# Where a store queue takes up the output mix, and when ScalarE makes its last neighbour copy, in a convolution phase on one core

### What does this kernel compute?

```python
# layer 0
h = relu(einsum('bchw,oc->bohw', x, pw1_w) + pw1_b)
sel = (h * mask)[:, :128]                      # mask: from the means of h
for i, (ksz, base) in enumerate([(3, dw3), (5, dw5), (7, dw7)]):
    w = base[:k][None] * (1.0 + scale) + shift # scale, shift per image
    outs.append(dw_conv(sel, w, ksz))
out = einsum('bchw,oc->bohw', concatenate(outs), sel_pw) + pw_b + x
# layer 1, x is the output of layer 0
f = fftshift(fft2(einsum('bchw,mc->bmhw', x, w_in)))
x_enh = ifft2(ifftshift(f * gain)).real        # gain: from a histogram of |f|
return x + einsum('bmhw,cm->bchw', x_enh, w_out)
```

### What does the change do?

SyncE issues a group's first two convolution stores, then the mix's store and loads of the group before, then the other two convolution stores. The first group of the phase has no mix between, and the mix of the last group comes at the end. ScalarE makes the fourth neighbour copy of each block after the second eviction of the block's last group (behind `high_taps`) and ahead of the last two evictions; the other three stay where they were.

```diff
-            def conv_group(n, j, g):
-                for s in range(4):
+            def conv_group(n, j, g, slots):
+                for s in slots:
                     sp.wait_ge(conv_out, n * P + j * 16 + (4 * g + s + 1 + CR))
...
             def phase_c(n, mix):
                 if mix:
                     start_mix(n, True)
-                with sp.Fori(0, J4 - 1) as j:
+                def groups(j, g, before):
+
+                    conv_group(n, j, g, (0, 1))
+                    if mix and before:
+                        mix_group(n, j if g else j - 1, (g + 3) % 4, before > 1)
+                    conv_group(n, j, g, (2, 3))
+
+                for g in range(4):
+                    groups(0, g, 2 if g else 0)
+                with sp.Fori(1, J4 - 1) as j:
                     for g in range(4):
-                        conv_group(n, j, g)
-                        if mix:
-                            mix_group(n, j, g, True)
+                        groups(j, g, 2)
                 for g in range(4):
-                    conv_group(n, J4 - 1, g)
-                    if mix:
-                        mix_group(n, J4 - 1, g, False)
+                    groups(J4 - 1, g, 1 if g else 2)
                     if g == 1:
...
+                if mix:
+                    mix_group(n, J4 - 1, 3, False)
...
                         if s == 1 and (more or i == 0 or g < 2):
                             high_taps(n, jj * 8 + (i * 4 + g + 2), g % 2)
-                    if more or i == 0:
-                        side_piece(jj * 2 + (i + 1), 1 - i, g)
+                        if s == (3 if g < 3 else 1) and (more or i == 0):
+                            side_piece(jj * 2 + (i + 1), 1 - i, g)
```

### Where does the old version spend its time?

The page is one execution under the profiler, slowest core; times in us unless marked ns, Lnnn a source line. Parts: engine busy times, 40 slices in busy tenths (PEclk is TensorE's granted clock), DMA queues, the critical chain, the costliest instruction groups (busy, mean ns, idle before and its releaser), DMA issues.

```text
span 4763.8 us, 104735 instructions
## 1 busy us (share of the span) xinstructions
PE 4127.5 (87%) x31008; PEld 2895.1 (61%) x31008; DVE 2859.5 (60%) x5691; ACT 2560.2 (54%) x4265; POOL 1471.2 (31%) x1416
## 2 busy tenths in 40 slices
PE   7789978899788997889978999789997899878973
PEld 4676657666566655666557565665656656566650
DVE  5772479624785257942679427793368823787233
ACT  5674556545565455654656436564466644665520
POOL 1335213351143502344024440334303252123520
PEclk9899989999899998999989999899998999988985
DMA  5369639995499945998569984699747997489948
GB/s 164 118 191 336 232 109 315 321 327 189 136 308 322 329 165 158 317 326 294 168 189 312 324 295 141 212 313 325 268 143 235 308 333 250 128 266 305 337 158 295
DMA packets 869368, 1186.30 MB, mean 249 GB/s; under 512 B 122622, under 2 KB 519343, under 8 KB 869072
## 3 DMA queue, kind: packets, MB, share of 16 engines
q1 hardware_dynamic: 819920, 1144.61, 72.5%
q0 software_dynamic: 49152, 37.87, 3.9%
HBM read 666.27 MB, written 478.15 MB: 240 GB/s over the span
## 4 chain that ended last, share of the span: by engine, by line
PE 55%; DVE 17%; issue 10%; DMA 9%; SPq 4%; ACT 4%; DVEq 1%; ACTq 0%
PE ps L1309 21%; PE ps L1319 9%; DMA conv_out<-work 7%; PE ps L1256 6%; PE ps L1168 5%; DVE work L865 4%; PE ps L1152 3%; DVE yst L890 2%; DVE work L870 2%; ACT side L568 2%; DVE work L716 2%; PE ps L1157 2%; PE ps L1175 2%; PE ps L1164 1%; SPq L320 1%
## 5 line engine op out<-in xcount | busy, mean ns | idle before, releaser
L1256 PE MATMUL ps<-work,arena 128*128 128x384 f16 x3072 | 1067.3, 347 | 119.7 <-DVE work L870 85.7
L922 DVE SCALAR_TENSOR_TENSOR yst<-ps,xr 128x512 f32<-128x512 f32 x512 | 329.9, 686 | 1052.5 <-PE ps L1309 1027.9
L1256 PE MATMUL ps<-work,side 128*128 128x224 f16 x3072 | 824.8, 269 | 91.3 <-ACT side L568 91.3
L471 POOL DMA_DIRECT2D ends<-arena x384 | 209.6, 548 | 2124.1 <-DVE arena L725 1213.6
L1309 PE MATMUL ps<-work,pwh 128*128 128x512 f16 x3072 | 754.6, 382 | 64.8 <-issue 64.8
L595 ACT COPY work<-ps 128x384 f32<-128x384 f32 x1024 | 482.2, 488 | 581.9 <-PE ps L1256 327.8
L1256 PE MATMUL ps<-work,ends 128*128 128x192 f16 x3072 | 780.7, 254 | 0.0
L865 DVE TENSOR_TENSOR work<-work,k_mask 128x2304 f16<-128x2304 f16 x512 | 692.3, 1352 | 4.9 <-PE ps L1256 1.3
L1256 PEld LDWEIGHTS ps<-work,arena 128*128 (+1 forms) x3072 | 445.7, 145 | 244.2 <-issue 216.6
L506 POOL TENSOR_TENSOR work<-work 128x1536 f16<-128x1536 f32 x128 | 396.9, 3100 | 635.3 <-ACT work L620 635.3
L1309 PEld LDWEIGHTS ps<-work,pwh 128*128 128x128 f16 x3072 | 303.6, 104 | 376.6 <-issue 76.3
(11 more groups left out here) (197 smaller groups left out, 6435.2 us busy)
## 6 DMA issues: line engine op xcount, KB each, us to landing
xr<-in_x SPq DMA_DIRECT2D x512, 512.0 KB, 7.3
conv_out<-work SPq DMA_DIRECT2D x1024, 192.0 KB, 4.3
block_out<-yst SPq DMA_DIRECT2D x256, 512.0 KB, 5.9
xr<-block_out SPq DMA_DIRECT2D x256, 512.0 KB, 5.7
out<-yst SPq DMA_DIRECT2D x256, 512.0 KB, 4.4
arena<-conv_out SPq DMA_DIRECT2D x128, 768.0 KB, 8.2
work<-conv_out SPq DMA_DIRECT2D x120, 768.0 KB, 8.0
work<-in_onehot SPq DMA_DIRECT2D x40, 585.0 KB, 4.7
```

Of the source, the lines that this page charges most:

```text
L922: ins = V.scalar_tensor_tensor(out=yst[g][:, h, :], in0=ps[2 * g + h][:, :], scalar=1.0 / (PW1_SCALE * PW_SCALE), in1=xr[s][:, h, :], op0= ...
L1256: return T.matmul(out, lhs, rhs, start=start, stop=stop, skip_group_check=True)
```

### What were the times without the change?

| | before |
|---|---|
| median of three runs | 4768.18 us |
| profiled execution, its own time / its span | 4765.58 / 4763.8 us |
| PE busy | 4127.5 us (87%) |
| DVE busy | 2859.5 us (60%) |
| ACT busy | 2560.2 us (54%) |
| stores of the convolution, L369 | 1024, median 4.3 us to landing |
| stores of the mix, L333 | 256, median 4.4 us to landing |
| loads of xr for the mix, L326 | 256, median 5.7 us to landing |
| neighbour copies, L568 | 256, mean 1794 ns |

### Did it help?

The kernel needs nearly the same time, 0.17% less.

| | before | after |
|---|---|---|
| median, us (14 runs each) | 4767.14 | 4756.61 |
| ratio, with 95% interval | | 0.9983 (0.9975 to 0.9991) |
| profiled execution: own time / span | 4765.58 / 4763.8 | 4754.21 / 4752.4 |
| phase C of the first image, us | 173.5 | 165.8 |
| phase C of the other seven, mean, us | 216.5 | 216.1 |

The kernel is 10.5 us (0.17%) faster, clear of the measurement's uncertainty. The time lies in the forecast range, but the gain is 0.44 of the 24 us forecast, and under the 0.2% above which the largest chance lay. Phase C is measured in the trace from VectorE's write of `pwl` to the end of the last eviction. Of the gain, 7.7 us are in the first image, whose phase C has no mix; the other seven gained 0.4 us each on average, where the images of one run differ by 3 us or more among themselves.

What follows compares the result with a forecast made beforehand. The prediction took VectorE to bound phase C, with the DMA share capping gains at 42 us. Early copy 25 us plus queue order 7 us made 32, cut to about 24 us: 4744 us, range 4716 to 4770.

Steps and rivals of the forecast that it cites:

- 24 us forecast: Whole kernel: 25 us from the early copy plus 7 us from the queue order, 32, cut to about 24 us.
- the largest chance: Whole kernel: faster by over 0.2%, chance 0.63.
- the slot waits become harmless once they stand behind the split: ScalarE in phase C: slot waits move from first to third slot, where it has slack; about 1 us per image, 7 us.
- the copy's gain in all 56 block starts: Block starts, 7 in each of 8 images: TensorE's wait shrinks 0.9 us each, 50 us at most; VectorE gets about 25.
- The way to the other side: Mixed groups: late third and fourth stores make ScalarE delay TensorE 0.15 us more in each of 224; about 4790 us; slower, 0.13.
- the DMA share as a cap: Mixed images: the DMA share of 0.97 caps the gain at some 3% of about 200 us, 6 us each, 42 in all.
- VectorE sets the pace of phase C: Later images' phase C: VectorE is busiest, 150.42 of 165 us; time can come only out of its 14.6 idle us per window.

### Why the direction was right and the size wrong

- **Main cause.** The change moves ScalarE's fourth neighbour copy of a block ahead of two evictions, and issues the transfers of the mix (the output of the image before) between the stores of the second and the third of four staging slots. It paid clearly only in the first image, which has no mix: its phase C (the convolutions) fell from 173.5 to 165.8 us, because TensorE no longer stands at each block's start until the neighbour copy ends, and with it VectorE's wait for ScalarE's tap split in that phase fell from 9.2 to 1.5 us. In the seven images with the mix phase C hardly moved, from 216.5 to 216.1 us. There one wait was exchanged for another: TensorE's wait for the copy fell (91.3 to 13.5 us in the run), and ScalarE's wait for the landing of a slot's store rose from 245.9 to 425.9 us, so that VectorE idled behind the tap split as long as before (108.2 and 103.3 us). Four staging slots are too few for stores that are issued and land as late as here. With eight slots, the same bytes and the same order, that wait shrank to 12.0 us, mixed phase C to 202.6 us, and the kernel took 4669.72 us (ratio to before 0.9806).
- **Step that failed: the slot waits become harmless once they stand behind the split.** The prediction moved them from the first slot to the third and counted about 1 us gained per image, as ScalarE has slack. They did move (in the mixed images 235 us at the first slot before, 381 us at the third after), but grew, 4.76 us in one traced block, more than the slack of one group took there. The next split slipped with them.
- **Step that failed: the copy's gain in all 56 block starts.** The prediction gave VectorE about 25 us from the early copy at 7 block starts in each of 8 images. The first image alone gave 7.7 us for its 7 starts, more than the half microsecond each that was assumed; the 49 others gave next to nothing (0.4 us per image with both parts of the change, not clear of the spread of images). With the copy made early and the queue left as it was, the mixed phases even rose to 219.9 us and the kernel took 4780.94 us (before: 4767.79): the first slot's waits in the blocks' second groups rose from 59 to 172 us, and they stand ahead of the split there.
- **The way to the other side was real, but it needs the old place of the copy.** The prediction named the third and fourth stores landing too late, and 4790 us (its own 0.15 us in each of 224 groups would be 34 us, or 4802). With the new order alone the kernel took 4848.54 us: the third slot's wait (108 us in the last groups of the blocks) then stands ahead of the fourth neighbour copy, and TensorE's wait for that copy was 169.5 us over 56 block starts, 3.0 us each in place of 1.6. The early copy takes it out of that chain. So the two parts are one change: the early copy alone is 13.2 us slower, the new order alone 80.8 us slower, and together they are 10.5 us faster.
- **Step that failed: the DMA share as a cap.** The prediction read a share of 0.97 at 310 GB/s as leaving 3%. With eight slots the same engines moved 340 GB/s at a share of 1.03, and a mixed phase C lost 13.5 us, over twice the 6 us of that cap. A share of 0.97 did not tell how much more could be moved. The forecast sum did not hang on this step, as the cap of 42 us stood above it. The Trainium skill, "Perfetto Trace Analysis", section "Identifying the Most-Contended Engine", advises to judge DMA by HBM utilization and not by occupancy, since 16 DMA engines make occupancy misleading; the two windows, 0.97 at 310 and 1.03 at 340 GB/s, agree.
- **What was right.** VectorE sets the pace of phase C where nothing holds it up: with eight slots it was busy 148.94 of 150 us, and its busy time in the sixth image's whole phase C is 192 to 193 us before, after and with eight slots. All that could be won was its idle time behind the split, and the eight slots won nearly all of it (9.3 us left in the run). The forecast range, 4716 to 4770 us, took in the time before as well, so that the measured time lies in it says little.
- **What makes the slots come free late** is in good part GpSimd's 18 neighbour transfers per block. Cut to one partition each, with four slots kept, they brought mixed phase C to 203.2 us and the kernel to 4667.72 us, though they carry only some 0.6 of 8 MB per block, and 0.5 were cut. Halving the mix's store, 1 MB less per block, gave 203.0 us. While GpSimd issues them, SyncE's own issues take 0.67 us on average, and 0.41 at other times. Why the early copy alone makes the waits of the second group so much longer is shown in part: the first group's evictions come sooner, but SyncE still has the mix's transfers to issue, so the first slot's store is issued 3.6 us after its eviction in place of 2.4. No run takes that delay away alone.
- **What stays open.** TensorE's granted clock differed too: in the sixth image's steady stretch it was 0.94 before, 0.96 after, 0.90 with the new order alone and 1.00 with eight slots. In that stretch before, some 20 us were at 1.2 GHz, with eight slots none; one such piece began at 3130.6 us, when TensorE had stood still for the copy since 3129.1. The matmuls of that phase C kept TensorE busy for 185.7, 184.9, 188.9 and 177.9 us in these four kernels. So a stall of TensorE may have cost more than its own length; no run parts this from the waits themselves.

### What carries over to other kernels?

When a wait is moved in an engine's order, ask what stands behind its new place. With the slot waits ahead of a copy that TensorE needed, the kernel was 80.8 us slower than before; with the copy moved ahead of them it was some 92 us faster than that, though the slot waits grew from 270 to 426 us. Where a store's landing releases a small ring of buffers, look at the longest waits, at how long after the eviction the store is issued, and at other queues' bursts before reordering: with eight slots and the change together the kernel was 92.9 us faster than before, with the change alone 10.5. And test the two halves of a change apart, as they may be worth something only together.

### What did the runs show that was not expected?

- Two parts that each slow the kernel, by 0.30% and 1.73%, make it 0.17% faster together.
- Taking 0.5 of 8 MB per block from another engine's transfers gave about as much time as taking 1 MB from the stores' own queue (89 and 97 us of the kernel after). Both end near what VectorE needs, so the sizes are not a price per byte.
- An issue of SyncE took up to 2.5 us, and 0.67 us on average, while GpSimd issued its transfers, and 0.41 us otherwise.
- The DMA engines' share reads 0.97 at 310 GB/s and 1.03 at 340 GB/s in the same phase of the same work.
